# A decoder layer on eight cores: the context stage's loads asked for a group earlier, in four parts

## What was changed

Loading is cut into four parts, at three slots of group 11 and at entry of group 12. Three of the four k tiles of the key and value weights (they lie where groups 8 to 10 had their data) and the first two tiles of rows come in group 11, step 1 of chunk 0; the value bias and the query weights in chunk 2; the feature blocks at the last node; the fourth k tiles at the entry of group 12. GpSimd sets the three buffers (featk, vext, KVb) in group 11, chunk 3, in place of VectorE at the entry of the last window. The first chunk of group 12 has two context pieces instead of five, and all later pieces move back by three ticks.

```diff
     if not more:
-        return int(kind == "step" and slot[2] < 5)
+        return int(kind == "step" and slot[2] < (2 if g == 0 and slot[1] == 0 else 5))
...
+CONTEXT_LOADS = {NGT - NG - 1: {("step", 0, 1): "rows", ("step", 2, 6): "weights", ("node", 3): "features"},
+                 NGT - NG: {("enter",): "rest"}}
+CTX_LOADS = 9
...
-                    if not more and slot == ("enter",) and G == G0:
-                        context_loads()
+                    if G in CONTEXT_LOADS and slot in CONTEXT_LOADS[G]:
+                        context_loads(CONTEXT_LOADS[G][slot])
...
-                def context_loads():
-
-                    sp.wait_ge(ag_full, heads_by(w))
-                    sp.wait_ge(work_full, ring.at[("UT", G0 - 1, NCK - 1)] + 1)
-                    for st in range(2):
-                        sp.dma_start(sh.cx[:, st, :], ctx_in[st * P:(st + 1) * P, :]).then_inc(cx_in[st], 16)
-                    sp.dma_start(sh.WK, w6[W_KEY]).then_inc(ctx_loaded, 16)
-                    sp.dma_start(sh.WV, w6[W_VALUE]).then_inc(ctx_loaded, 16)
-                    sp.dma_start(sh.bv, rows3[0:HID].partition_broadcast(P)).then_inc(ctx_loaded, 16)
-                    sp.wait_ge(ctx_zero, 2)
-                    for h in range(4):
-                        sp.dma_start(sh.featk[h * XD:(h + 1) * XD, h * XF:(h + 1) * XF], wfeat[1]).then_inc(ctx_loaded, 16)
-                    sp.dma_start(sh.WQ, w6[W_QUERY]).then_inc(wq_loaded, 16)
-
+                def keys_and_values(k0, k1):
+
+                    sp.wait_ge(work_full, ring.at[("UT", NGT - NG - 2 + k1 // KT, NCK - 1)] + 1)
+                    sp.dma_start(sh.WK[:, k0:k1], w6[W_KEY][:, k0:k1]).then_inc(ctx_loaded, 16)
+                    sp.dma_start(sh.WV[:, k0:k1], w6[W_VALUE][:, k0:k1]).then_inc(ctx_loaded, 16)
+
+                def context_loads(part):
+
+                    if part == "rows":
+                        keys_and_values(0, KT - 1)
+                        for st in range(2):
+                            sp.dma_start(sh.cx[:, st, :], ctx_in[st * P:(st + 1) * P, :]).then_inc(cx_in[st], 16)
+                        return
+                    if part == "weights":
+                        sp.wait_ge(ag_full, NH * NWIN)
+                        sp.dma_start(sh.bv, rows3[0:HID].partition_broadcast(P)).then_inc(ctx_loaded, 16)
+                        sp.dma_start(sh.WQ, w6[W_QUERY]).then_inc(wq_loaded, 16)
+                        return
+                    if part == "features":
+                        sp.wait_ge(ctx_zero, 1)
+                        for h in range(4):
+                            sp.dma_start(sh.featk[h * XD:(h + 1) * XD, h * XF:(h + 1) * XF], wfeat[1]).then_inc(ctx_loaded, 16)
+                        return
+                    keys_and_values(KT - 1, KT)
                     sp.wait_ge(og_ready, NG - 1)
...
+                    if slot == ("step", 3, 6) and G + 1 == NGT - NG:
+
+                        pool.wait_ge(ag_full, NH * NWIN)
+                        nc.gpsimd.memset(sh.featk, 0.0).then_inc(ctx_zero, 1)
+                        pool.wait_ge(heads_ready, NH * NWIN)
+                        chain.link(nc.gpsimd.memset(sh.vext, 1.0))
+                        nc.gpsimd.memset(sh.KVb, 0.0).then_inc(ctx_zero, 1)
...
-                if not more:
-
-                    dve.wait_ge(ag_full, heads_by(w))
-                    dve.wait_ge(values_ready, heads_by(w))
-                    nc.vector.memset(sh.featk, 0.0).then_inc(ctx_zero, 1)
-                    nc.vector.memset(sh.vext, 1.0).then_inc(ctx_zero, 1)
-                    nc.vector.memset(sh.KVb, 0.0).then_inc(ctx_zero, 1)
```

More of the change, by code:

```diff
@@ L697, in _ @@
                 if not more:
-                    sp.wait_ge(ctx_loaded, 16 * 7)
+                    sp.wait_ge(ctx_loaded, 16 * CTX_LOADS)
                     sp.wait_ge(wq_loaded, 16)
@@ L783, in context @@
                             if st == 0:
-                                pe.wait_ge(ctx_loaded, 16 * 7)
+                                pe.wait_ge(ctx_loaded, 16 * CTX_LOADS)
                         for c in range(2):
@@ L1077, in keep_sums @@
                 def keep_sums():
-                    act.wait_ge(ctx_zero, 3)
+                    act.wait_ge(ctx_zero, 2)
                     act.wait_ge(kv_used, NST)
@@ L1298, in context @@
                     if st == 0:
-                        pool.wait_ge(ctx_loaded, 16 * 7)
+                        pool.wait_ge(ctx_loaded, 16 * CTX_LOADS)
                     if st >= 2:
```

## The computation

```python
# 1. gated delta rule over 512 positions: 16 heads, a state of 128 x 128 for each
q, k, v = (silu(dconv_causal(x @ W, cw, cb)) for ...); a = sigmoid(x @ Wa + ba); beta = sigmoid(x @ Wb + bb)
err = einsum(St, k_t) - v_t
St = a_t * St - (b_t * err) * k_t
o_t = einsum(St, q_t)
x = x + (norm(o) * sigmoid(x @ Wg)) @ Wo
# 2. linear attention on a context of 1024 rows x 512, 16 heads of 32, 64 features
k, v = heads(ctx @ Wk.T + bk), heads(ctx @ Wv.T + bv)
k_prime = relu(einsum(k, Wkf)) * mask
kv, k_sum = einsum(k_prime, v), sum(k_prime)
x = x + (einsum(q_prime, kv) / (einsum(q_prime, k_sum) + 1e-08)) @ Wo.T + bo
# 3. a routed token block with a gated MLP of 1408
```

## The kernel as it stood

| | us |
|---|---|
| median of 3 runs | 1076.69 |
| lowest and highest | 1074.16, 1094.81 |
| profiled execution, time | 1074.03 |
| profiled execution, span of the slowest core | 1072.3 |
| spans of the 8 cores | 1060.3 to 1072.3 |
| TensorE, weight loads, VectorE, GpSimd, ScalarE busy | 869.1, 742.7, 686.4, 545.8, 300.0 |

### Profiler output for the unedited kernel

The page is one execution under the profiler, slowest core; times in us unless marked ns, Lnnn a source line. Parts: engine busy times, 40 slices in busy tenths (PEclk is TensorE's granted clock), DMA queues, the critical chain, the costliest instruction groups (busy, mean ns, idle before and its releaser), DMA issues. The chain is left out here.

```text
span 1072.3 us, 17671 instructions; the slowest of 8 cores (1060.3 to 1072.3 us)
## 1 busy us (share of the span) xinstructions
PE 869.1 (81%) x6084; PEld 742.7 (69%) x6084; DVE 686.4 (64%) x2258; ACT 300.0 (28%) x807; POOL 545.8 (51%) x932
## 2 busy tenths in 40 slices
PE   4862688887798899779789887689898996578897
PEld 4862687776797888568678775478667885356683
DVE  2861867767597787868898988636636568214221
ACT  2440223322242333223333432114222332012210
POOL 3341865657476566666577667517646656000000
PEclk9986668785798798688989995579999898588999
DMA  7846456453567666474857621652222114139000
GB/s 218 257 125 140 95 119 93 143 121 95 141 138 183 94 210 131 128 163 128 164 157 162 178 65 51 161 171 51 85 77 55 50 46 137 65 123 340 1 1 20
DMA packets 48616, 130.89 MB, mean 122 GB/s; under 512 B 13648, under 2 KB 15888, under 8 KB 46864
## 3 DMA queue, kind: packets, MB, share of 16 engines
q1 hardware_dynamic: 45552, 126.61, 45.9%
q10 hardware_dynamic: 2976, 3.16, 1.0%
HBM read 127.60 MB, written 2.36 MB: 121 GB/s over the span
## 5 line engine op out<-in xcount | busy, mean ns | idle before, releaser
L1292 POOL TENSOR_TENSOR gs<-gs,D 128x336 f32<-128x336 f32 (+3 forms) x128 | 130.1, 1036 | 73.7 <-DMA gs<-packed_rows 73.7
L1535 DVE TENSOR_TENSOR tmp<-gs,ec 128x240 f32<-128x240 f32 (+7 forms) x480 | 121.7, 254 | 51.6 <-POOL gs L1292 36.8
L1538 DVE TENSOR_TENSOR ec<-ec,tmp 128x240 f32<-128x240 f32 (+7 forms) x480 | 128.7, 268 | 16.5
L1216 POOL TENSOR_TENSOR D<-D,A 128x32 f32<-128x32 f32 (+6 forms) x224 | 100.3, 448 | 16.1 <-DVE u L1554 0.4
L752 PE MATMUL qkvb<-xnT,wt 128*128 128x131 f32 x576 | 90.6, 316 | 9.2 <-DVE z L1416 8.3
L752 PE MATMUL yacc<-xnT,wt 128*128 128x131 f32 x576 | 85.9, 304 | 10.3 <-DVE z L1416 9.9
L752 PEld LDWEIGHTS qkvb<-xnT,wt 128*128 128x128 f32 x576 | 85.0, 226 | 12.8 <-issue 11.3
L752 PE MATMUL ag<-xnT,wt 128*128 128x128 f32 x672 | 93.0, 288 | 0.0
L752 PEld LDWEIGHTS yacc<-xnT,wt 128*128 128x128 f32 x576 | 80.5, 216 | 13.9 <-issue 12.5
L1335 POOL TENSOR_TENSOR mL<-mL,mask 128x256 f32<-128x256 f32 (+2 forms) x48 | 30.2, 633 | 114.3 <-ACT mL L1152 111.1
L752 PEld LDWEIGHTS ag<-xnT,wt 128*128 128x128 f32 x672 | 86.3, 202 | 2.9 <-issue 0.5
(11 more groups left out here) (224 smaller groups left out, 1686.0 us busy)
## 6 DMA issues: line engine op xcount, KB each, us to landing
wt<-in_wall SPq DMA_DIRECT2D x56, 512.0 KB, 5.0
wt<-in_wall SPq DMA_DIRECT2D x32, 768.0 KB, 6.1
gs<-packed_rows SPq DMA_DIRECT2D x32, 576.0 KB, 5.8
gs<-packed_rows SPq DMA_DIRECT2D x32, 280.0 KB, 6.1
wt<-in_wall SPq DMA_DIRECT2D x24, 256.0 KB, 4.8
Wgu<-in_wgu SPq DMA_DIRECT2D x2, 2816.0 KB, 26.1
bbc<-beta_rows SPq DMA_DIRECT2D x4, 1024.0 KB, 5.0
W<-in_w SPq DMA_DIRECT2D x3, 1024.0 KB, 12.4
```

The costliest lines, as they stand in the source:

```text
L1216: mul = lambda out, x0, x1: chain.link(nc.gpsimd.tensor_tensor(out, x0, x1, ALU.mult))
L1292: nc.gpsimd.tensor_tensor(g, g, view(D, N % 2 * ROWS + ROW_AT[t0], [1, n], [0, qw]), ALU.mult).then_inc(dg_ready, 1)
L1535: chain.link(tt(tm, view(gs, N % NSLOT * 2 * ROWS + QW * ROW_AT[t], [QW * ROW(t), NH], [1, wd]), view(ec, e0, [QW * CH, NH], [0, wd]), ALU ...
L1538: ins = tt(rest, rest, tm, ALU.subtract)
```

## Timing with the edit

The edit cost 0.73% of the run time.

| | before | with the change |
|---|---|---|
| time of the profiled execution, us | 1074.03 | 1083.42 |
| lowest time, us | 1074.16 | 1081.71 |
| median of 5 runs, us | 1093.59 | 1083.42 |
| ratio to before, 95% interval | | 1.0073, 1.0041 to 1.0105 |
| span of the slowest core, us | 1072.3 | 1081.7 |

Some executions on all eight cores are disturbed (the 1093.59 of before is one), and the ratio compares the undisturbed ones alone: 0.73% more time, some 8 us.

The account below looks back on a forecast made before the run. TensorE's data wait was taken to bound the entry, TensorE's work the later stage. Net 10 to 11 us gained, less 1 to 2 us for late rows: about 9.5 us off 1075, so 1066 us, range 1058 to 1074.

Parts of the forecast that it names:

- TensorE's 10.03 us wait for the feature blocks: Context stage's first key product: TensorE idles 10.03 us until the feature blocks land; forecast net gain 10 to 11 us agrees.
- VectorE's 15.09 us wait behind it: At the same entry, VectorE's recurrence waits 15.09 us for a state product standing behind the key products in TensorE's order.
- so the 15.09 us go: First chunk keeps only the transposes; the first key product comes a chunk later, loads there, so VectorE's 15.09 us wait vanishes.
- The pieces that left the first chunk: Two key pieces and a value piece come back: about 7.4 us at the low clock, estimated 4 to 5 at the higher.
- the higher clock: TensorE's clock granted later in the stage, 0.96 against 0.59, at which the returning pieces were priced at 4 to 5 us.
- The early loads: At entry they can delay the packed rows GpSimd waits for (4.98 us before); 1 to 2 us may be lost.
- The zeroing: Leaves VectorE, whose first chunk waited for TensorE anyway: nothing gained; GpSimd gets about 2 us more, with slack.
- The way to a slower kernel that was named: Entry: packed rows over 6 us late, last quarter late, low clock longer; gain eaten, about 1078 us; no chance of its own.

## Review

### Why the kernel became slower, and the prediction wrong

The change was forecast to bring the kernel from about 1075 to 1066 us. It took 1083.42 us, a ratio of 1.0073 (1.0041 to 1.0105). The direction was wrong.

**The main cause.** The kernel became slower because the first chunk of the last window carries two context pieces instead of five, so the whole context stage ends three ticks later. (The scan has 64 chunks; the last window begins with chunk 48, and a stretch runs from where VectorE starts one chunk to where it starts another, in the median of the cores.) With that one line changed and all loads left at entry, the stretch from chunk 58 to chunk 63 takes 66.2 us and that from chunk 63 to the end 169.4 us (61.3 and 165.7 before, 67.1 and 169.5 with the whole change); with the early loads alone they take 61.3 and 165.8 us. The full change loses 9.6 us there and gains 3.2 us between chunks 44 and 52. This is read from one profile of each kernel. The whole time with the one line changed did not decide (ratio 0.9878, 0.9716 to 1.0040). Nor is the early loads' share of the whole excluded: from chunk 44 to the end it is 436.7 us before, 439.6 with the line alone, 441.1 with the loads alone and 443.0 with both, while the cores of one profile differ by some 11 us.

**The wait for the loads: true, its worth too large.** The forecast read TensorE's 10.03 us wait for the feature blocks, and VectorE's 15.09 us wait behind it, and took them all as time to be had. The waits did go. But with the loads brought in time on most cores and all five pieces left in place, the stretch from chunk 44 to 52 fell only from 113.2 to 109.6 us, and that from chunk 44 to the end by 5.1 us (ratio 0.9931, 0.9885 to 0.9978). The step that failed is "so the 15.09 us go", in two ways. Both waits were read on the slowest core alone. On that core the stretch did fall by 10.4 us, from 120.5 to 110.1; but on five of the eight cores TensorE waited only 6.9 to 8.0 us and VectorE 9.4 to 9.9 us, and the median core gained 3.2 us. And a wait was counted by its length without asking which wait comes next. That is VectorE's subtraction of the mean, which empties the PSUM bank that the next product in TensorE's order wants: TensorE still idled for 3.03 us ahead of the first key product, and VectorE still waited 5.80 us behind the key products.

**The pieces that left the first chunk: priced once, at 4 to 5 us.** The forecast put the three pieces at their own TensorE time at the higher clock and let them come back somewhere. Already against a gain of 3.2 us that price leaves nothing; what the pieces did cost made the kernel plainly slower.

At the entry the higher clock did not come. One chunk later the first key products still took 5.2 to 6.5 us over the cores, at a granted clock of 0.56 to 0.72, so for the greater part at the lower of its two levels (5.2 to 6.4 us at 0.58 to 0.71 before), where two later key pieces on core 5 took 4.0 us at 1.00. The first chunk took 15.7 us with two pieces and 20.7 with five and no wait, but the three chunks behind it 43.6 us instead of 38.2, with as many pieces in them, at a clock of 0.92 instead of 1.00 on core 5. So by chunk 52 the pieces' leaving had brought nothing: 110.0 us from chunk 44 to 52 with two pieces in the first chunk, 109.6 us with five and no wait.

In the end they cost 9.6 us. On core 0 TensorE was idle for 11.2 us between chunks 58 and 63 instead of 7.7. In the last chunk the final sums, waiting 3.21 us for GpSimd, stood in front of the scan's transpose, 3.7 us on the path that ends the kernel. The Trainium skill, page "PSUM — Partial Sum Buffer", section "Engine vs sequencer instructions", says that matmuls start and complete in program order. The trace agrees: the update was ready at 904.98 us and its transpose ran at 909.07, behind the second sum, which began at 905.32, and the products on rT, which began at 907.06.

Catching up earlier did not rescue it. With six pieces in three chunks of group 12 the end was as before (61.3 and 166.0 us) and the first stretch 114.6 us, a ratio of 0.9999 (0.9942 to 1.0055). With six in three chunks of group 14 the last chunk was as before (165.9 us) and the stretch ahead of it took 70.5 us.

**The early loads: named as a risk, about the right size.** The forecast gave the delayed rows of the scan 1 to 2 us. GpSimd's wait for them rose from at most 5.0 to between 3.9 and 9.2 us over the cores, and VectorE lost 1.83 us on core 1. On core 7 the rows landed 10.1 us after they were asked for, behind the 1 MB of query weights, instead of 6.1 us. With the bias and the query weights asked for later GpSimd's wait was at most 3.8 us and the stretch from chunk 44 to 52 1.2 us shorter. What the forecast missed is that the early loads bring nothing here: the feature blocks and the fourth parts are asked for last and behind those rows, so with five pieces in the first chunk TensorE still waited 6.7 to 12.9 us, and with two pieces it hardly waited (at most 2.4 us) even when everything was asked for at entry.

**The zeroing: nothing, as forecast.** The three fills took VectorE 1.7 us. Without them it stands at the first chunk sooner, but waits 5.09 us instead of 3.17 for the next product, which comes 5.8 us behind its last update (U) of the group before in both kernels (medians of the cores).

**The other side.** The way to a slower kernel that was named (late rows, a late last quarter, the clock) would have shown at the entry. The entry gained; nothing was said of the end.

What stays open: why the pieces cost nearly as much in groups 12 and 14 as at the end. With six pieces in chunks 49 to 51 these took 49.2 us instead of 38.2, at a granted clock of 0.85 instead of 1.00 in the median; with six in group 14 the stretch from chunk 58 to 63 took 70.5 us instead of 61.3, at 0.89 instead of 0.96, with TensorE idle for no longer than before. What lowered the clock no run separates. In the change's own loss there the clock has no part on four of the cores: they took 66.1 to 66.4 us at a clock of 0.99, with TensorE idle for 11.2 us.

### What to carry to other kernels

A wait on the engine that sets the pace is worth at most its length less the next wait under it; look in the same rows for what becomes ready second to last, and look at every core, since the slowest one of a profile can show the longest wait. Work taken out of a slot has to be priced twice, by what it leaves behind (idle time, or the same low clock for the work that moves up) and by what it meets where it now ends, and with a fixed number of slots a shift by three moves the end of the stage by three. Before loads are asked for earlier, look for the one that comes last: here neither early part was it.

### What the runs showed of the hardware that was not expected

How little the last stretch varies: over the eight cores of the profile before it is 165.5 to 166.0 us from chunk 63 to the end, while the cores' spans differ by 12 us. With the change it is 169.0 to 171.3 us. A difference of 4 us that whole times could not show (a ratio of 0.9878 with an interval of 0.9716 to 1.0040 for the pieces alone) is plain there. This does not hold for every stretch or profile: from chunk 44 to 52 the cores before took 112.1 to 120.5 us, and with the early loads alone two cores took 180 us for the end.

The granted clock of TensorE in chunks 49 to 51 went with where the pieces stood. With five pieces in the first chunk it was 1.00 on six cores and 0.96 on two, with two pieces 0.90 to 0.92 on seven cores and 0.78 on one, for the same number of products on each core to a few.
